# Layer 1 of a two-layer transformer kernel: where the first half of the tokens is routed

### What is the reference?

```python
def _L1_xattn_ref(x1, x2, wq, wk, wv, wo, bo):       # 16 heads of 16, keys from 1601 rows of context
    ...
    attn = jax.nn.softmax(dots, axis=-1)
    out = jnp.einsum('bhnm,bhmd->bhnd', attn, v)
    return out @ wo.T + bo

def _L1_ffn_ref(x, router_w, w1, b1, w2, b2):        # N = 2048, E = 8, C = 384
    logits = x_flat @ router_w.T
    probs = jax.nn.softmax(logits, axis=-1)
    chosen_e = jnp.argmax(probs, axis=-1)
    chosen_p = jnp.max(probs, axis=-1)
    onehot = jax.nn.one_hot(chosen_e, E, dtype=jnp.float32)
    pos = jnp.take_along_axis(jnp.cumsum(onehot, axis=0), chosen_e[:, None], axis=1)[:, 0] - 1.0
    kept = pos < C
    buf = jnp.zeros((E, C, D), dtype=x.dtype).at[chosen_e, pos_c].add(x_flat * kept[:, None].astype(x.dtype))
    ...

    x = x + _L1_xattn_ref(_layernorm(x, axis=-1), ctx_1024, ...)
    x = x + _L1_ffn_ref(_layernorm(x, axis=-1), ...)
```

### What was edited?

The tile slots of the first half begin 5 positions earlier, at 193, and each is cut in two, one part behind each half of a position. The first half's `shift`, `gates` and `slots` move from `route1` to VectorE's positions 205 to 208 of the attention, its exponential to ScalarE's position 206, its counting matmuls to TensorE behind position 208, and its eight scattered stores to GpSimd at the end of its list in the attention. The code of the moved parts is the same, now in functions with the half and the PSUM bank as arguments. The logits are no longer copied out of PSUM.

```diff
+HALVES = [(0, EARLY_TILES), (EARLY_TILES, NT)]
...
+def count_places(pe, T, c, psum, r, q, bank):
+
+    pe.wait_ge(r.onehot_ready, q + 1)
+    if q:
+        pe.wait_ge(r.slot_ready, q)
+    oh = r.onehot_b[:, slice(*HALVES[q]), :].rearrange("p t e -> p (t e)")
+    n = (HALVES[q][1] - HALVES[q][0]) * E
+    T.matmul(psum[:, bank, P:P + n], c.upper_b[:], oh, start=True, stop=True)
+    T.matmul(psum[:, bank, TOTAL:TOTAL + n], c.ones_b[:], oh, start=True, stop=True).then_inc(r.pos_done, 1)
...
+def send_tile(nc, d, r, xy, t):
+    nc.gpsimd.indirect_dma_start(d.xbuf1, bass.IndirectOffsetOnAxis(ap=r.send[:, t:t + 1], axis=0), xy[:, t, :], None,
+                                 bounds_check=E * CAP1 - 1, oob_is_err=False).then_inc(r.sent, DMA)
...
     POS = STEPS * KT
-    SLOT0 = POS - KT + LAG + 1
-    AVT, OUT9, YT, LOGIT = 3, 4, 5, 6
+    SLOTS9 = EARLY_TILES + 4
+    SLOT0 = POS - KT - EARLY // QUARTERS + 1
+    slot_at = {SLOT0 + i: i for i in range(SLOTS9)}
+    GATES_AT, COUNT_AT = SLOT0 + SLOTS9, SLOT0 + SLOTS9 + 3
...
+    AVT, LOGIT = (MAXS + 2 * (n % MAX_PLACES) for n in (LAST_MAX - 1, LAST_MAX))
+    OUT9, YT = AVT + 1, LOGIT + 1
...
+                if n == GATES_AT + 1:
+                    exp_gates(act, nc, r, 0)
                 if n < POS:
...
-                slot(n - SLOT0)
-            dve.wait_ge(r.logit_done, EARLY_TILES)
-            V.tensor_copy(r.logits[:], psum[:, LOGIT, 0:EARLY_TILES * E]).then_inc(logits_kept, 1)
+                if n in slot_at:
+                    slot(slot_at[n])
+                if n == GATES_AT:
+                    shift(dve, V, st, psum, r, 0, LOGIT)
+                    gates(dve, V, st, c, r, 0)
+                    slots(dve, V, st, c, psum, r, xy, 0, OUT9)
...
+            pool.wait_ge(r.slot_ready, 1)
+            for t in range(EARLY_TILES):
+                send_tile(nc, d, r, xy, t)
...
-            def slot(i):
-
+            def slot(i, half):
+
+                if half:
+                    if 0 <= i - 3 < EARLY_TILES:
+                        turn_y(pe, T, c, psum, r, y, i - 3, YT, 1)
+                    if i == 4:
+                        pe.wait_ge(max_free, MAX_PLACES + LAST_MAX + 1)
+                    if 0 <= i - 4 < EARLY_TILES:
+                        project_logits(pe, T, psum, r, i - 4, LOGIT, (i - 4) * E)
+                    return
                 if i == 0:
-                    pe.wait_ge(max_free, PLACES_READ)
+                    pe.wait_ge(max_free, MAX_PLACES + LAST_MAX)
...
-                if 0 <= i - 3 < EARLY_TILES:
-                    turn_y(pe, T, c, psum, r, y, i - 3, YT, 1)
-                if 0 <= i - 4 < EARLY_TILES:
-                    project_logits(pe, T, psum, r, i - 4, LOGIT, (i - 4) * E)
...
-                slot(n - SLOT0)
+                    if n in slot_at:
+                        slot(slot_at[n], cc)
+                if n == COUNT_AT:
+                    pe.wait_ge(r.x_ready, EARLY_TILES)
+                    count_places(pe, T, c, psum, r, 0, OUT9)
...
-                if t >= FROM + 4:
-                    if early == 0:
-                        pool.wait_ge(slot_ready, 1)
-                    send_tile(early)
-                    early += 1
-            for t in range(early, FROM):
-                send_tile(t)
-            pool.wait_ge(slot_ready, 2)
+            pool.wait_ge(r.slot_ready, 2)
             for t in range(FROM, NT):
-                send_tile(t)
-            pool.wait_ge(sent, NT * DMA)
+                send_tile(nc, d, r, xy, t)
+            pool.wait_ge(r.sent, NT * DMA)
...
-                if t == FROM + 1:
-                    gates(0)
-                if t == FROM + 3:
-                    slots(0)
-            shift(1)
-            gates(1)
-            slots(1)
+            shift(dve, V, st, psum, r, 1, LOGIT)
+            gates(dve, V, st, c, r, 1)
+            slots(dve, V, st, c, psum, r, xy, 1, COLS)
```

More of the change, by code:

```diff
@@ L1937 @@
 EARLY_TILES = 8
+HALVES = [(0, EARLY_TILES), (EARLY_TILES, NT)]
+SKIPPED = 1.0e6
+TOTAL = 2 * P
 MAX_STEP = 400
@@ L2115, in route1_state @@
     r.rstd = sb("rstd9", [P, NT], F32)
-    r.logits = sb("logits9", [P, EARLY_TILES * E], F32)
     r.avT_done, r.avT_ready = sem("avT_done9"), sem("avT_ready9")
@@ L2122, in route1_state @@
     r.step, r.number_ready = sem("step9"), sem("number_ready9")
-    return r
+    r.probs = sb("probs9", [P, NT, E], F32)
+    r.top = sb("top9", [P, NT, E], F32)
+    r.top_at = sb("top_at9", [P, NT, E], U32)
+    r.at = sb("at9", [P, NT], F32)
+    r.row = sb("row9", [P, NT], F32)
+    r.onehot = sb("onehot9", [P, NT, E], F32)
+    r.onehot_b = sb("onehot9_b", [P, NT, E], BF16)
+    r.tot = sb("tot9", [P, NT, E], F32)
+    r.incl = sb("incl9", [P, NT, E], F32)
+    r.where = sb("where9", [P, NT, E], F32)
@@ new lines, in route1_state, with shift @@
+    r.pos = sb("pos9", [P, NT], F32)
+    r.kept = sb("kept9", [P, NT], F32)
+    r.first = sb("first9", [P, NT], F32)
+    r.place = sb("place9", [P, NT], F32)
+    r.send_f = sb("send_f9", [P, NT], F32)
+    r.send = sb("send9", [P, NT], I32)
+    r.shifted, r.exps = sem("shifted9"), sem("exps9")
+    r.onehot_ready, r.pos_done, r.slot_ready, r.sent = (sem(n + "9") for n in ("onehot_ready", "pos_done", "slot_ready", "sent"))
+    return r
+def shift(dve, V, st, psum, r, q, bank):
+    a0, a1 = HALVES[q]
+    ts, n = slice(a0, a1), a1 - a0
+    dve.wait_ge(r.logit_done, a1)
+    lg = psum[:, bank, 0:n * E].rearrange("p (t e) -> p t e", e=E)
+    st.wait(st(V.tensor_reduce(r.row[:, ts], lg, AX.X, ALU.max)))
+    V.tensor_tensor(r.probs[:, ts, :], lg, r.row[:, ts].unsqueeze(2).broadcast_to([P, n, E]), ALU.subtract).then_inc(r.shifted, 1)
@@ new lines, in gates @@
+def gates(dve, V, st, c, r, q):
+    a0, a1 = HALVES[q]
+    ts, n = slice(a0, a1), a1 - a0
+    dve.wait_ge(r.exps, q + 1)
+    st.wait(st(V.tensor_reduce(r.row[:, ts], r.probs[:, ts, :], AX.X, ALU.add)))
+    st.wait(st(V.reciprocal(r.row[:, ts], r.row[:, ts])))
+    st.wait(st(V.tensor_tensor(r.probs[:, ts, :], r.probs[:, ts, :], r.row[:, ts].unsqueeze(2).broadcast_to([P, n, E]), ALU.mult)))
+    for t in range(a0, a1):
+        st(V.max(r.top[:, t, :], r.probs[:, t, :]))
+    st.wait()
+    for t in range(a0, a1):
+        st(V.max_index(r.top_at[:, t, :], r.top[:, t, :], r.probs[:, t, :]))
+    st.wait()
+    st.wait(st(V.tensor_copy(r.at[:, ts], r.top_at[:, ts, 0])))
+    st(V.tensor_scalar(r.first[:, ts], r.at[:, ts], float(CAP1), None, ALU.mult))
+    st.wait(st(V.tensor_tensor(r.onehot[:, ts, :], c.iota[:, 0:E].unsqueeze(1).broadcast_to([P, n, E]),
+                               r.at[:, ts].unsqueeze(2).broadcast_to([P, n, E]), ALU.is_equal)))
+    V.tensor_copy(r.onehot_b[:, ts, :], r.onehot[:, ts, :]).then_inc(r.onehot_ready, 1)
@@ new lines, in flat, with slots @@
+def flat(x, q):
+    return x[:, slice(*HALVES[q]), :].rearrange("p t e -> p (t e)")
+def slots(dve, V, st, c, psum, r, xy, q, bank):
+    a0, a1 = HALVES[q]
+    ts, n = slice(a0, a1), a1 - a0
+    dve.wait_ge(r.pos_done, q + 1)
+    st.wait(st(V.tensor_copy(flat(r.tot, q), psum[:, bank, TOTAL:TOTAL + n * E])))
+    for e in range(E):
+        st(V.tensor_tensor_scan(r.incl[:, ts, e], c.ones[:, 0:n], r.tot[:, ts, e], r.incl[:, a0 - 1, e:e + 1] if q else 0.0, ALU.mult, ALU.add))
+    st.wait()
+    st.wait(st(V.tensor_tensor(flat(r.where, q), psum[:, bank, P:P + n * E], flat(r.incl, q), ALU.add)))
+    st.wait(st(V.tensor_tensor(r.where[:, ts, :], r.where[:, ts, :], r.tot[:, ts, :], ALU.subtract)))
+    st.wait(st(V.tensor_tensor(r.where[:, ts, :], r.where[:, ts, :], r.onehot[:, ts, :], ALU.mult)))
+    st.wait(st(V.tensor_reduce(r.pos[:, ts], r.where[:, ts, :], AX.X, ALU.add)))
+    st(V.tensor_scalar(r.kept[:, ts], r.pos[:, ts], float(CAP1) + 0.5, None, ALU.is_lt))
+    st(V.tensor_scalar(r.place[:, ts], r.pos[:, ts], float(CAP1), -1.0, ALU.min, ALU.add))
+    st.wait()
+    st(V.tensor_tensor(r.place[:, ts], r.place[:, ts], r.first[:, ts], ALU.add))
+    st(V.tensor_scalar(r.send_f[:, ts], r.kept[:, ts], -SKIPPED, SKIPPED, ALU.mult, ALU.add))
+    st(V.tensor_copy(xy[:, ts, 2 * D + 1], r.top[:, ts, 0]))
+    st.wait()
+    st(V.tensor_tensor(r.send_f[:, ts], r.send_f[:, ts], r.place[:, ts], ALU.add))
+    st.wait()
+    V.tensor_copy(r.send[:, ts], r.send_f[:, ts]).then_inc(r.slot_ready, 1)
@@ new lines, in count_places, with exp_gates @@
+def count_places(pe, T, c, psum, r, q, bank):
[6 more added lines that the diff above has]
+    T.matmul(psum[:, bank, TOTAL:TOTAL + n], c.ones_b[:], oh, start=True, stop=True).then_inc(r.pos_done, 1)
+def exp_gates(act, nc, r, q):
+    act.wait_ge(r.shifted, q + 1)
+    ts = slice(*HALVES[q])
+    nc.scalar.activation(r.probs[:, ts, :], r.probs[:, ts, :], ACT.Exp).then_inc(r.exps, 1)
@@ L2215, in attention1 @@
     score_done, exp_done, prob_used = sem("score_done8"), sem("exp_done8"), sem("prob_used8")
-    logits_kept = sem("logits_kept9")
```

(35 more changed lines are left out.)

### What did one profiled run look like?

How to read it: one execution, slowest core, us unless ns; L and a number is a source line. 1 busy time by engine, 2 the same in 40 slices (tenths; PEclk the granted TensorE clock), 3 DMA queues, 4 the chain that set the end, 5 groups by cost and what they waited for, 6 DMA issues and landing times. The chain is left out here.

```text
span 1671.5 us, 30334 instructions
## 1 busy us (share of the span) xinstructions
PE 1470.2 (88%) x9954; PEld 723.3 (43%) x9957; DVE 1133.7 (68%) x2659; ACT 913.9 (55%) x1909; POOL 451.0 (27%) x404
## 2 busy tenths in 40 slices
PE   7886999999979829999664999999999999739998
PEld 3433444444438516666430233333333334527776
DVE  8715777777735637766687999999999993611111
ACT  4553777777730103333230799999999997312221
POOL 6532666656621523333312000000000000221111
PEclk9987999999989859999875899999999999859999
DMA  6445222226327431121212010000000100523441
GB/s 217 137 145 161 87 87 88 87 87 202 92 90 265 135 105 51 55 60 47 101 61 49 14 26 14 15 25 14 22 18 14 26 2 2 196 86 125 134 143 47
DMA packets 102490, 139.18 MB, mean 83 GB/s; under 512 B 16064, under 2 KB 80199, under 8 KB 101967
## 3 DMA queue, kind: packets, MB, share of 16 engines
q1 hardware_dynamic: 95950, 123.58, 23.5%
q0 software_dynamic: 6400, 13.83, 2.5%
HBM read 81.42 MB, written 60.47 MB: 85 GB/s over the span
## 5 line engine op out<-in xcount | busy, mean ns | idle before, releaser
L2296 ACT ACTIVATE prob<-psum 128x512 f32<-128x512 f32 (+1 forms) x832 | 445.8, 595 | 93.9 <-PE psum L2420 82.2
L2334 DVE TENSOR_REDUCE mx<-psum 128x2 f32<-128x802 f32 x512 | 470.3, 987 | 21.4 <-PE psum L2404 20.4
L2434 PE MATMUL psum<-prob,big 128*32 128x256 f32 (+1 forms) x3328 | 266.3, 392 | 4.6 <-ACT accs L2290 4.6
L908 POOL TENSOR_SCALAR attention_room<-attention_room 128x416 f32<-128x416 f32 x128 | 200.2, 1564 | 172.8 <-DVE attention_room L942 172.7
L2404 PE MATMUL psum<-k,q 48*128 48x401 f16 x1024 | 183.9, 355 | 30.6 <-DVE mx L2334 15.5
L951 DVE CUSTOM_DVE_ANT_0 mask_area<-psum,mask_area 128x416 f32<-128x416 f32 x256 | 140.6, 587 | 51.7 <-PE psum L991 51.7
L918 ACT ACTIVATE attention_room<-mask_area,attention_room 128x416 f32<-128x416 f32 x256 | 162.1, 636 | 22.2 <-DVE attention_room L951 22.2
L2420 PE MATMUL psum<-q,k 49*128 49x512 f16 (+1 forms) x832 | 167.1, 387 | 0.0
L2377 POOL TENSOR_TENSOR rstd<-var,mhalf 128x1 f32<-128x1 f32 x8 | 5.1, 637 | 526.0 <-DVE var L1438 526.0
L976 PE MATMUL psum<-mask_area,attention_room 128*64 128x512 f32 (+1 forms) x512 | 137.4, 616 | 1.0 <-DVE big L936 1.0
L927 ACT COPY mask_area<-psum 128x512 f32<-128x512 f32 (+1 forms) x128 | 95.5, 746 | 68.5 <-PE psum L1008 61.9
(11 more groups left out here) (282 smaller groups left out, 2101.6 us busy)
## 6 DMA issues: line engine op xcount, KB each, us to landing
xbuf_d<-zeros SPq DMA_DIRECT2D x8, 2064.0 KB, 10.9
big<-in_w SPq DMA_DIRECT2D x16, 1024.0 KB, 9.2
w<-in_w SPq DMA_DIRECT2D x2, 4096.0 KB, 23.6
xbuf_d<-zeros SPq DMA_DIRECT2D x1, 6168.0 KB, 29.3
rows<-xbuf_d SPq DMA_DIRECT2D x8, 771.0 KB, 4.7
rows<-xbuf_d SPq DMA_DIRECT2D x40, 129.0 KB, 2.1
k<-k_d SPq DMA_DIRECT2D x32, 150.1 KB, 3.2
qh_d<-high SPq DMA_DIRECT2D x32, 128.0 KB, 1.8
```

What stands on the lines that cost most here:

```text
L908: nc.gpsimd.tensor_scalar(prob[u % TLAG][:, 0, :], prob[u % TLAG][:, 0, :], recip[:, u % TLAG, 0:1], None, ALU.mult).then_inc(pool_scaled, 1)
L2296: nc.scalar.activation(prob[0:n_keys, i % NP, :], psum[0:n_keys, SCORE + i % SCORE_PLACES, :], ACT.Exp, scale=DK1 ** -0.5).then_inc(exp_do ...
L2334: V.tensor_reduce(out, psum[:, place(n):place(n) + G0, 0:MAX_BLOCK], AX.X, ALU.max).then_inc(max_free, 1)
L2434: mm = T.matmul(psum[s * VW:(s + 1) * VW, ACC, cols], vS[0:n_keys, t, h * VW:(h + 1) * VW], prob[0:n_keys, (n * SUB + s) % NP, cols], star ...
```

### What were the times without the change?

| | us |
|---|---|
| median of 3 runs (1673.54 to 1678.39) | 1677.26 |
| the profiled execution, its own time | 1673.22 |
| its span | 1671.5 |
| VectorE's first and last instruction in `route1` start at | 1436.25, 1471.49 |
| first matmul of `experts1` | 1490.19 |

### What was predicted before the run?

The prediction took the kernel there as bound first by the stage boundary, then by VectorE. Plus 9.0 us for a later routing start and minus 5.0 us in the routing gave plus 4 us, 1681 us, range 1676 to 1686.

### What happened to the run time?

Change in run time: +0.32%.

The changed kernel takes 1679.7 us (median of 15 runs, 1676.09 to 1682.13), the kernel before in the same session 1673.87 us (15 runs, 1671.44 to 1678.79). The ratio is 1.0032, with a 95% interval of 1.0024 to 1.0040: slower by 5.4 us by that ratio, 4.0 to 6.7 (the medians alone lie 5.8 us apart). Of the profiled executions the span after is 1674.3 us, before 1671.5 us.

The account below looks back on a forecast made before the run.

Parts of the forecast that it names:

- The sum: Whole kernel: plus 9.0 us at the attention's end minus 5.0 us in the routing, so plus 4 us, forecast 1681 us.
- the less favoured outcome of the two: Whole kernel: slower by over 0.3%, chance 0.37, against 0.55 for a time within 0.3%.
- The minus term: Routing stage: 6.3 us of VectorE's gates and slots leave; 4.5 us credited there plus 0.5 us for norms, minus 5.0 us.
- The other 0.5 us of the minus term: Routing stage, GpSimd: norms no longer queue behind scattered stores, a gain of 0.5 us.
- the routing's end: Second half's stores, the wait for them to land and the experts: stay as they are, no change.
- The plus term: Attention's end: eight scattered stores hold GpSimd 9.9 us from 1434.6, so routing starts near 1445.2 instead of 1436.2, plus 9.0 us.
- VectorE itself costs little: Attention's end: 3.0 us of slots end near 1434.6, two tile slots leave the tail, which would end by 1435.4.
- The other side: Attention's end: GpSimd's stores do not hold the other engines; only gains remain, minus 5 to 6 us, or 1671.5 us.

### Why was the prediction right, and which terms of it were mis-sized?

What made the kernel slower by 5.4 us is the place of eight indirect DMA stores. They stand last in GpSimd's list of the attention's block (a block is a stage, in which every engine has its own list), and in the traces no engine starts the next stage before that block is left: TensorE stood idle for 13.71 us until the release, where it had been idle for 1.27 us in the kernel before. With only these stores put back behind the norms of the routing stage, and everything else of the change kept, the kernel took 1671.44 us against 1675.59 us of the kernel before in that session, a ratio of 0.9978 (0.9966 to 0.9990), and TensorE's first routing instruction came 12.08 us sooner. With four of the eight kept in the attention the ratio was 1.0013 (0.9998 to 1.0027). In what follows, the mark is VectorE's last row maximum, which the change does not touch, and times of single parts are from one profiled execution of each kernel.

Point by point:

- The sum was plus 4 us, 1681 us, most likely within 0.3% with a fair chance of slower. Measured were 1679.7 us and plus 5.4 us (4.0 to 6.7), a ratio of 1.0032, so the less favoured outcome of the two, at its edge. From the mark to the experts the two profiled executions differ by 6.99 us. The direction held, and the mechanism of a loss at the boundary that outweighs a gain in the routing.
- That 1681 us lies so near 1679.7 us is in part luck. It stands on 1677.26 us for the kernel before, of which 15 runs gave 1673.87 us; from there plus 4 us would have been 1677.9 us. And the two terms were both too small, so that their errors partly cancel.
- The minus term, 5.0 us from 6.3 us of VectorE's gates and slots taken out of the routing loop, measured 5.86 us from TensorE's first routing instruction to the second half's `shift` (27.16 us before, 21.30 after). The loop went from VectorE's pace to TensorE's, as argued: TensorE was busy for 13.02 of 14.60 us. But its pace was 3.63 us for two token tiles, about 1.8 us each and not 2.0, so this part was put too low at 4.5 us.
- The other 0.5 us of the minus term, for norms that no longer wait behind stores on GpSimd, is not borne out. With the stores put back behind the norms this stretch took 21.92 us, 0.62 us more than in the changed kernel, but 0.54 us of that was there 8.6 us into the routing, before any store, with TensorE's granted clock at 0.50 from 7 to 8 us where it was 1.00 in the changed kernel. That leaves 0.08 us for the stores.
- The prediction took the routing's end, from the second half's `shift` to the experts, as unchanged, because GpSimd already stood idle there; this was nearly so: 26.77 us from `shift` to the experts before, 26.47 after.
- The plus term, 9.0 us for a later start of the routing, is the step that was most mis-sized: it measured 13.15 us (TensorE's first routing instruction 53.44 us after the mark before, 66.59 after). Four parts make the difference, and they add up to it.
  - The indices of the first half's stores were expected 51.8 us after the mark (1434.6 in the trace of before) and came after 53.5, 1.7 us later. The sum let the attention's last exponentials end where they had ended before, 47.67 us after the mark; they ended 49.79 us after it, and with only the tile slots moved early they already ended at 49.67. The earlier slots cost ScalarE's stream 2.0 us, for which there was no term.
  - GpSimd starts its first store 0.83 us after the indices, not 0.3: plus 0.5. The trace of before has this gap too, between the second half's indices and stores.
  - The stores take 10.02 us from first start to last end, 9.87 had been read: plus 0.15.
  - The release comes 2.24 us after the last store's end, not 0.4: plus 1.8. The prediction counted GpSimd's own time and left out a wait behind it. With three one-column powers, 1.63 us in all, put behind the last store the release came only 0.38 us later, so GpSimd is free in that time. With four stores in the attention the last one landed 3.2 us after its start instead of 2.6, and the release came 3.67 instead of 3.21 us after that start. This fits a block that is left once its last store has landed; it is not shown beyond these single executions.
- "VectorE itself costs little" held only roughly. The attention's own end moved by plus 1.20 us, where minus 0.4 was expected. With only the tile slots moved it was plus 0.28. The other 0.92 came with the moved arithmetic: TensorE's last transposes started 0.42 us later (0.12 us of it in ScalarE's exponentials, the rest behind them, where the counting matmuls stand), and the slots on VectorE held the last normalization until 0.54 us after those transposes, against 0.04 us.
- The other side was named rightly: without the stores' hold the time was put at 1671.5 us, and the kernel that has them elsewhere takes 1671.44 us. That the two times agree is luck again, as 1671.5 us stands on 1677.26 us. The gain is nearer 4 us (3.7 by the timed ratio, 3.99 in the trace) than 5 to 6: the routing starts 1.07 us later after the mark than before, and its way to the second half's `shift` is 5.24 us shorter.

The Trainium skill, DMA: Bandwidth & Descriptors, section Anatomy of one DMA — SWDGE (gpsimd) path, gives a DMA from GpSimd a fixed cost of about 2.0 us, most of it until the write is confirmed in the target memory, plus the bytes at 436 GB/s. By that page a store of 128 rows of 514 floats, 0.26 MB, is estimated at 2.6 us. This case's trace agrees: in the changed kernel the last store before the routing landed 2.6 us after its start, and its sixteen stores took 2.4 to 3.4 us. The 3.2 us with four stores lie above the estimate.

### What carries over to other kernels?

Work moved ahead of a stage's boundary shortens the next stage only if it is also finished before the boundary: look for the last instruction of the moved chain on every engine, not on the busy ones alone, and ask what else stands at that boundary. Leave in the later stage the part that nobody waits for there; here VectorE's 6 us belonged in the attention and GpSimd's 10 us in the routing, where it had idle time. Count for a store at the end of a stage more than its issue: here the next stage started 3.2 us after the start of the last store, and the store occupied GpSimd for 0.97 us of that.

### What did the runs show that was not expected?

- With an indirect store at the end of the attention's block, and no wait for it written, the next stage started 3.2 to 3.7 us after the last store's start, 0.5 to 0.9 us after its landing. Where no store was open it started 0.3 us after the last compute instruction. At the end of the routing, where a wait for all stores is written, the next stage (its first loads of `rows`) started 3.6 to 4.3 us after the last store's start in the six traces. So leaving out the wait saves little. Which instruction at the block's end does the waiting, the records do not show.
- TensorE's idle time of 13.71 us cost the next stage nothing at its start. Its granted clock was 0.50, which is 1.2 GHz, in the first stretch of the routing in both kernels (1445.33 to 1449.00 after, 1436.26 to 1439.93 before), and the first residual came 4.42 us after TensorE's first instruction, 4.49 before, where the idle time had been 1.27 us. With the stores put back behind the norms, after 1.63 us of idle time, the clock was 1.00 in the first microsecond of the routing, but then 0.50 from 2 to 8 us into it, where the changed kernel had 1.00 again from 7 us on. Its third residual came later, after 8.62 us instead of 8.08. Why the full clock came back later there, the runs do not show.
- The six profiled kernels share their code up to the mark, and they reach it between 1378.74 and 1386.56 us. Spans alone, plus 2.8 us, would have made the loss look half of what the timed runs and the marked stretches show.
